# Input blocks loaded amid the first attention steps, four cosine products on VectorE, and one weight conversion moved

### What is the reference?

```python
x = x + attention(grouped_conv(x, cond) )      # 2048 tokens x 512, float32
x = x + ffn_with_lora(mix(x, cond))
# attention: int4 weights with scales per 128 rows; 32 query heads, 8 key/value heads of 128,
# 64 sequences of 32 tokens
q, k, v = dequant_matmul(h, qw_q, s_q), dequant_matmul(h, qw_k, s_k), dequant_matmul(h, qw_v, s_v)
q, k = q * cos + rotate_half(q) * sin, k * cos + rotate_half(k) * sin
p = softmax(where(causal, q @ k.T / sqrt(128), lowest))
out = dequant_matmul(p @ v, qw_o, s_o)
```

### What was edited?

x is no longer loaded in four blocks together: block 0 goes out ahead of the second swap of keys, and block n+1 after the turn of step n+1's keys. VectorE's wait for x is split to match. All four cosine products of the second step go from GpSimd (three of them) to VectorE, two ahead of and two behind the sum of the softmax; ScalarE's exponential goes between the second and third copy of queries, and TensorE's last slices of heads 0 and 1 go ahead of `turn_values(0)`. At steps 4, 8, ..., 28 ScalarE's second conversion of output weights moves from behind the last copy of queries to behind the first rescale of keys and values.

```diff
--- before.py
+++ after.py
@@ -252,6 +252,10 @@
                 sp.wait_ge(wv_ready, g)
                 load(g, C_V)
 
+            def load_xT(b):
+                here = (slice(None), slice(None), slice(b * BLOCK, (b + 1) * BLOCK))
+                sp.dma_start(acc[:, :].rearrange("p (k n) -> p k n", k=KT)[here], a["xT"][here]).then_inc(acc_in, 16)
+
             halves_of_head = ((0, 64), (64, 0))
 
             def swap_k(n):
@@ -287,12 +291,12 @@
             turn_k(0)
             sp.wait_ge(conv_done, TILES)
             load_wo(0)
-            for b in range(BLOCKS):
-                here = (slice(None), slice(None), slice(b * BLOCK, (b + 1) * BLOCK))
-                sp.dma_start(acc[:, :].rearrange("p (k n) -> p k n", k=KT)[here], a["xT"][here]).then_inc(acc_in, 16)
+            load_xT(0)
             swap_k(1)
             for n in range(STEPS - 1):
                 turn_k(n + 1)
+                if n < BLOCKS - 1:
+                    load_xT(n + 1)
                 g, b = n // BLOCKS, n % BLOCKS
                 if b == 0 and 0 < g < KV_HEADS - 1:
                     load_v(g + 1)
@@ -351,12 +355,12 @@
 
             def sine_q(n, h):
 
-                if n == 0:
-                    pool.wait_ge(q_cos_dve, h + 1)
+                if n < 2:
+                    pool.wait_ge(q_cos_dve, REP * n + h + 1)
                 elif h == DVE_HEAD:
-                    pool.wait_ge(q_cos_dve, REP + n)
+                    pool.wait_ge(q_cos_dve, 2 * REP + n - 1)
                 else:
-                    pool.wait_ge(q_cos, (REP - 1) * (n - 1) + h + (h < DVE_HEAD))
+                    pool.wait_ge(q_cos, (REP - 1) * (n - 2) + h + (h < DVE_HEAD))
                 nc.gpsimd.tensor_tensor(head(sin_q, h), head(sin_q, h), minus_sine, ALU.mult).then_inc(q_sin, 1)
 
             def cosine_k(n):
@@ -421,13 +425,11 @@
             take_qk(1, C_K)
             softmax_less_max(0)
             add_k(1)
-            cosine_q(1, 0)
             sine_q(1, 0)
+            sine_q(1, 1)
             softmax_norm(0)
-            for h in range(1, REP):
-                if h != DVE_HEAD:
-                    cosine_q(1, h)
-                sine_q(1, h)
+            sine_q(1, 2)
+            sine_q(1, 3)
             take_qk(1, C_Q)
             for n in range(1, STEPS - 1):
                 body(n)
@@ -615,8 +617,6 @@
                     copy_v(n)
                     take_q(n + 1, 2)
                     take_q(n + 1, 3)
-                    if new_wo:
-                        take_wo(n, 1)
                 else:
                     rescale_k(1, 0)
                     rescale_q(1, 0, (0, 1))
@@ -628,16 +628,17 @@
                     rescale_q(1, 1, (2, 3))
                     rescale_q(1, 2)
                     copy_v(0)
-                    for h in range(REP - 1):
-                        take_q(1, h)
+                    take_q(1, 0)
+                    take_q(1, 1)
                     exps(0)
-                    take_q(1, REP - 1)
+                    take_q(1, 2)
+                    take_q(1, 3)
                 for kt in range(KT - 1):
                     if k:
                         rescale_k(n + 2, kt)
                     rescale_v(n + 1, kt)
-                    if new_wo and kt == 1:
-                        take_wo(n, 2)
+                    if new_wo and kt < 2:
+                        take_wo(n, kt + 1)
                 if k:
                     take_k(n + 2)
                 take_v(n + 1)
@@ -923,13 +924,19 @@
                         add_out(p, p // BLOCKS, p % BLOCKS, u // KT, (u % KT,))
 
                 turn_scores(n)
+                if 0 < n <= BLOCKS:
+                    dve.wait_ge(acc_in, 16 * n)
                 add(0)
                 softmax_max(n)
                 if n == 0:
-                    cosine_q(1, DVE_HEAD)
+                    cosine_q(1, 0)
+                    cosine_q(1, 1)
                 add(1, 2, 3)
                 softmax_sum(n)
                 softmax_reciprocal(n)
+                if n == 0:
+                    cosine_q(1, 2)
+                    cosine_q(1, 3)
                 add(4, 5)
                 turn_probs(n)
                 add(6, 7)
@@ -948,7 +955,6 @@
                 if n == 0:
                     for h in range(REP):
                         take_wo(0, h)
-                    dve.wait_ge(acc_in, 16 * BLOCKS)
             def add_last(n, *units):
                 for u in units:
                     add_out(n, KV_HEADS - 1, n % BLOCKS, u // KT, (u % KT,))
@@ -1166,9 +1172,11 @@
                 for h in range(REP):
                     query(1, h, 2)
                 scores(0)
+                query(1, 0, 3)
+                query(1, 1, 3)
                 turn_values(0)
-                for h in range(REP):
-                    query(1, h, 3)
+                query(1, 2, 3)
+                query(1, 3, 3)
                 pe.wait_ge(hT_ok, TILES)
 
             def queries_and_output(n):
```

### What did one profiled run look like?

How to read it: one execution, slowest core, us unless ns; L and a number is a source line. 1 busy time by engine, 2 the same in 40 slices (tenths; PEclk the granted TensorE clock), 3 DMA queues, 4 the chain that set the end, 5 groups by cost and what they waited for, 6 DMA issues and landing times.

```text
span 923.9 us, 17867 instructions
## 1 busy us (share of the span) xinstructions
PE 885.2 (96%) x6779; PEld 680.0 (74%) x6779; DVE 639.3 (69%) x968; ACT 668.4 (72%) x1120; POOL 582.4 (63%) x478
## 2 busy tenths in 40 slices
PE   6999499999999999999999999999999999899997
PEld 2445288878887888788878887887888787667776
DVE  1633278878888888888888887888888778545222
ACT  2467478888888888888888888888888887453432
POOL 0304687778677868777777788778877666412211
PEclk9999699999999999999999999999999999999999
DMA  8955221212121212121311212121211113101112
GB/s 311 383 215 194 91 64 30 82 35 70 24 81 36 70 23 81 35 78 30 89 49 43 72 44 70 24 81 35 70 23 24 24 31 114 46 1 46 34 36 69
DMA packets 34055, 68.36 MB, mean 74 GB/s; under 512 B 4865, under 2 KB 14089, under 8 KB 30514
## 3 DMA queue, kind: packets, MB, share of 16 engines
q1 hardware_dynamic: 33970, 67.22, 23.4%
HBM read 46.23 MB, written 4.19 MB: 55 GB/s over the span
## 4 chain that ended last, share of the span: by engine, by line
PE 65%; POOL 21%; issue 6%; ACT 5%; DVE 2%; SPq 1%; DMA 1%; POOLq 0%; ACTq 0%; DVEq 0%
PE bank L1077 13%; PE bank L1078 12%; POOL work L360 11%; POOL work L350 9%; PE bank L1120 7%; PE bank L1121 7%; PE bank L1004 6%; PE bank L1049 4%; PE bank L1144 4%; PE bank L1010 3%; PE bank L1146 3%; ACT work L548 2%; PE bank L1271 2%; PE bank L1131 1%; PE bank L1252 1%
## 5 line engine op out<-in xcount | busy, mean ns | idle before, releaser
L908 DVE SCALAR_TENSOR_TENSOR acc<-bank,wo_scale,acc 128x512 f32<-128x512 f32 x512 | 369.9, 740 | 83.6 <-PE bank L1121 81.6
L1077 PE MATMUL bank<-hT_hi,w 128*128 128x512 f32 x640 | 260.4, 407 | 14.5 <-ACT bank L555 14.3
L539 ACT ACTIVATE bank<-bank,scale 128x512 f32<-128x512 f32 x384 | 237.3, 663 | 43.1 <-PE bank L1078 35.3
L1078 PE MATMUL bank<-hT_lo,w 128*128 128x512 f32 x640 | 250.8, 392 | 0.0
L1120 PE MATMUL bank<-ctx_hi,wo 128*128 128x512 f32 x512 | 202.6, 396 | 1.0 <-DVE acc L908 0.6
L1121 PE MATMUL bank<-ctx_lo,wo 128*128 128x512 f32 x512 | 200.2, 391 | 0.0
L360 POOL TENSOR_TENSOR work<-work,con 128x512 f32<-128x512 f32 x128 | 174.2, 1373 | 9.4 <-DVE work L861 2.2
L1077 PEld LDWEIGHTS bank<-hT_hi,w 128*128 128x128 f32 x640 | 120.4, 188 | 60.4 <-ACT bank L555 25.3
L350 POOL TENSOR_TENSOR work<-work,con 128x512 f32<-128x512 f32 x93 | 120.1, 1292 | 51.5 <-ACT work L548 51.5
L1078 PEld LDWEIGHTS bank<-hT_lo,w 128*128 128x128 f32 x640 | 120.8, 189 | 21.2
L1120 PEld LDWEIGHTS bank<-ctx_hi,wo 128*128 128x128 f32 x512 | 96.3, 188 | 28.3 <-DVE acc L908 7.2
(11 more groups left out here) (112 smaller groups left out, 1200.7 us busy)
## 6 DMA issues: line engine op xcount, KB each, us to landing
acc<-in_x_taps SPq DMA_DIRECT2D x12, 1040.0 KB, 7.6
w<-in_qw SPq DMA_DIRECT2D x48, 256.0 KB, 4.1
work<-plain_k SPq DMA_DIRECT2D x64, 128.0 KB, 2.3
work<-work SPq DMA_DIRECT2D x64, 128.0 KB, 2.3
wo_land<-in_wo SPq DMA_DIRECT2D x8, 1024.0 KB, 5.1
wo_land<-in_x_taps SPq DMA_DIRECT2D x4, 1040.0 KB, 6.9
acc<-in_xT SPq DMA_DIRECT2D x4, 1024.0 KB, 11.4
out_x<-acc SPq DMA_DIRECT2D x16, 256.0 KB, 2.9
```

Of the source, the lines that this page charges most:

```text
L539: nc.scalar.activation(q_bank[h][:, :], q_bank[h][:, :], ACT.Copy, scale=scale_of(n // BLOCKS, C_Q + h, kt)).then_inc(q_scaled, 1)
L908: nc.vector.scalar_tensor_tensor(out=at, in0=(s_bank, v_bank)[k % 2][:, :], scalar=wo_scale[:, bass.ds(g * PARTS + KT * h + k, 1)], in1=at ...
L1077: nc.tensor.matmul(dst[:, :], at, hi, start=kt == 0, stop=False, skip_group_check=kt > 0)
L1078: return nc.tensor.matmul(dst[:, :], at, lo, start=False, stop=True, skip_group_check=kt > 0)
```

### How long did it take before?

| what | us |
|---|---|
| median of 3 runs (926.09 to 929.31) | 928.1 |
| the profiled execution: its time, its span | 925.68, 923.9 |
| TensorE busy | 885.2 (96%) |
| ScalarE, VectorE, GpSimd busy | 668.4, 639.3, 582.4 |
| one cosine product on GpSimd (L350), mean | 1.292 |
| one sine product on GpSimd (L360), mean | 1.373 |

### What happened to the run time?

Faster: a run takes 1.6% less time than it did.

The kernel took 912.83 us (median; 911.75 to 913.63) against 928.09 us: a ratio of 0.9837, interval 0.9816 to 0.9858. A second comparison gave 913.03 against 927.32 us, 0.9848 (0.9834 to 0.9863). So the change is worth 14 to 15 us. The profiled execution's span fell from 923.9 to 910.0 us.

The account below looks back on a forecast made before the run. Where the change acts, TensorE was taken to be bound by others: the key swap queued behind four x loads stops it 11.35 us. Sum: 928.1 - 11.3 (first attention steps) - 2.8 (moved conversion) = 914.0 us, between 911.0 and 918.0.

Parts of the forecast that it names:

- main cause: Second step's key swap, queued behind four 1 MB x loads: with one load ahead it should land near 88.8 us, not 99.39.
- first attention steps: Second step: context product about 10 us sooner than 110.94, plus VectorE's 0.93 us wait gone; 11.3 us gained in all.
- moved conversion: Steps with new output weights: second conversion no longer ahead of ScalarE's rescale, which held TensorE seven times; 2.8 us gained.
- The restart after it: Second step: TensorE's key and value slices restart at about 95.6 us and end near 101, 5.75 us from restart to context product.
- The 0.93 us wait of VectorE: Second step: VectorE's first addition waited 0.93 us for TensorE; this should vanish, as TensorE arrives ahead.
- Cosines off GpSimd: Second step: GpSimd without three cosines, 1.29 us each; its chain ends 14 us sooner, saving beyond 11.3 us hidden behind VectorE.
- The rival way to a slower kernel: Steps two to four: later x loads hold up two key swaps, 11.35 us each, giving 936.7 us; chance of slower 0.01.

### Why was the prediction right?

The forecast was 914.0 us, within 911.0 to 918.0; 912.8 us and, in a second comparison, 913.0 us were measured. The direction, the size and the main cause held. Several of its terms did not, and that the total fits so well is partly luck: the term for the first attention steps was 0.8 to 1.3 us too large, and the term for the moved conversion 0.7 to 1.0 us too small.

- **Main cause.** Four loads of x, 1 MB each, stood on the DMA queue ahead of the small swap that the second step's keys wait for. The swap landed 11.6 us after its issue; with one load ahead of it, 3.7 us. With the loads split, VectorE's wait for them with it, and nothing else changed, the kernel took 917.04 us instead of 927.33, and 8.5 us of that show within the step. With all four loads kept together but queued behind the swap it took 917.17 us. So the cause is what stood ahead of the swap, not the amount moved. By the Trainium skill, "DMA: Bandwidth & Descriptors", section "Queues, rings and completion order", each DMA engine consumes a queue's descriptors in ring order; the 11.6 us against 3.7 us of this case agree. No run put the swap on another queue, so it is not shown whether it would have been as late there: from 85 to 95 us the 16 DMA engines of the kernel before were busy all the time (a share of 1.01 and 1.04 in its windows of 5 us), at 368 to 385 GB/s.
- **The restart after it, 1.5 us too early.** The prediction had the swap landed at 88.8 us, about when GpSimd is free, and key and value slices restarted at 95.6. GpSimd waited 1.41 us for the keys, until 90.27, and TensorE restarted at 97.14, as ScalarE's exponential (94.75 us) stands ahead of the last two query copies and waited for GpSimd's subtraction.
- **The first attention steps, 11.3 us predicted, 10.0 to 10.5 measured** within the step, in two executions of the kernel after; VectorE's first addition moved from 120.46 to 110.34 us, TensorE's third output product from 121.62 to 111.10. The prediction's own steps did not add up to 11.3: a restart at 95.6 us and 5.75 us to the context product make 101.35 us, 9.6 us ahead of 110.94, and with the 0.93 us that VectorE's first addition waited for TensorE that is 10.5 us (10.9 with its rounded 101 us). With that sum the forecast would have been 914.4 to 914.8 us. That the steps then gave about the measured time has an offsetting error in it too: the restart was 1.5 us late, but the pieces behind it were shorter. From the context product to the turned scores it took 6.7 us, and 6.4 us in the other execution, and not 7.2. From the restart to the context product it took 5.19 us in one execution, in which TensorE was back at 2.4 GHz earlier (granted clock 0.95 from 100 to 105 us), and 5.94 us in the other (0.53), so the predicted 5.75 us was good within that spread. The 0.93 us wait of VectorE did vanish, and a new wait of TensorE for VectorE, 1.64 us, took its place, which the prediction had not put into its sum.
- **Cosines off GpSimd, held to be hidden behind VectorE for all that was beyond.** Partly so. With the split loads alone TensorE waits 3.0 us for GpSimd, and the cosines then bring 1.4 us (0.5 us in the timed runs, 916.51 us against 917.04); with x still loaded in one go they bring 1.9 us by the trace (924.65 us against 927.33 in the timed runs). What is left of the 3.8 us by which they shorten GpSimd's chain is hidden: in the kernel after, VectorE turns the scores at 109.00 us, right behind its weight conversion. These numbers hold for the cosines together with the new order of exponential, query copies and last query slices; the two were not measured apart.
- **The moved conversion, 2.8 us predicted, mis-sized.** The seven waits vanished and no other appeared, as predicted, but the move alone brought 3.7 us by the trace (0.53 us in each of seven steps; 3.5 to 3.8 us over all executions) and 4.1 us in the timed runs (923.23 us against 927.32, ratio 0.9937 to 0.9972). The sum had taken the waits of 0.40 us as the profile prints them. From start to start, each stop put 0.79 us between two matmuls that otherwise follow at 0.23 us, and 0.06 us more behind them.
- **The rival way to a slower kernel**, later x loads holding up later swaps, did not happen: TensorE's longest wait from 104 to 860 us was 2.3 us, and that one, for ScalarE late in the kernel, was there before. The one load ahead of the second swap cost GpSimd 1.41 us.

The parts by the traces, 8.5 for the loads, 1.4 to 1.9 for the cosines and 3.7 for the conversion, give 13.6 to 14.1 us; the two timed comparisons gave 15.3 and 14.3 us. The spans of the first two profiles differ by 13.9 us: 10.5 us of it lie in the second step's stage and 3.5 us between the second and the last step's exponential, so nothing is left over there. What the timed medians have beyond it is no more than the 1 to 2 us by which executions with the same code differ outside the changed stages.

### What carries over to other kernels?

When a small transfer on the critical path and bulk loads share one queue, look at how many bytes stand ahead of the small one when it is issued, and load only what the next step needs. Work moved off an engine is worth only what lies between that engine and the next limit: here about half of 3.8 us. An operation on a helper engine that is squeezed in ahead of one that the main engine waits for costs its wait times its count, and for TensorE more than the printed wait, as matmuls overlap in the record: compare start times. Put it right behind what the main engine needs next. And add up a forecast's steps once more before its total is written down: here they gave 10.5 us where 11.3 stood.

### What did the runs show of the hardware that was not expected?

VectorE's cosine products took more than twice as long beside GpSimd's sines. In the timeline of the kernel after, VectorE's first two cosine products ran mostly while GpSimd converted weights, the second two beside sines. GpSimd's two softmax operations, the subtraction (L390) and the norm (L394), each began during a cosine product and took 1.50 us:

```profile
92.52 1.29 DVE L862 TENSOR_TENSOR work<-work,con 128x512 f32<-128x512 f32 x2 [0.53 <-ACT work L550]
...
93.22 1.50 POOL L390 TENSOR_TENSOR work<-work,stat 128x512 f32<-128x512 f32 x1
...
95.91 2.94 POOL L364 TENSOR_TENSOR work<-work,con 128x512 f32<-128x512 f32 x2
...
96.31 3.08 DVE L862 TENSOR_TENSOR work<-work,con 128x512 f32<-128x512 f32 x2
...
98.80 1.50 POOL L394 TENSOR_TENSOR work<-work,stat 128x512 f32<-128x512 f32 x1
```

In the kernel before, with no VectorE operation beside them, the same two took 1.05 us:

```profile
102.31 1.05 POOL L386 TENSOR_TENSOR work<-work,stat 128x512 f32<-128x512 f32 x1
...
107.10 1.05 POOL L390 TENSOR_TENSOR work<-work,stat 128x512 f32<-128x512 f32 x1
```

The Trainium skill, "SBUF — State Buffer", section "SBUF: two separate sides", has it that a VectorE operation with two SBUF inputs and a GpSimd operation that reads SBUF take turns on a shared pair of ports; 1.54 us instead of 0.65 per cosine product agree. For VectorE the longer products were no loss, as it was idle again 0.94 us, waiting for GpSimd's norm, before it turned the probabilities. The subtraction's extra 0.45 us is another matter: the exponential and TensorE's restart wait for it. No experiment took it apart, so what it cost the kernel is not shown.

The granted clock fell in stops far shorter than the 11.35 us one. With the swap queued ahead of the four loads, a stop of 4.21 us was followed by a window at 0.50, which is 1.2 GHz. In it a group of eight score products started every 0.43 us, against every 0.22 us in the kernel after. The 1.4 us that GpSimd no longer waited for the swap were lost there in part.
